# Larger chunks of adj in the middle of a streamed graph layer (adj @ dropout(x), residual, layer norm) on 8 cores

### Which function is being tuned?

```python
def reference(x, adj, L0_gnn_u):        # x, u: (8192, 64) f32; adj: (8192, 8192) f32
    keep = (u >= 0.1).astype(x.dtype)
    x_drop = x * keep / (1.0 - 0.1)
    y = x + jnp.matmul(adj, x_drop)
    m = jnp.mean(y, axis=-1, keepdims=True)
    v = jnp.var(y, axis=-1, keepdims=True)
    return (y - m) / jnp.sqrt(v + 1e-05)
```

### What does the change do?

Only the list of chunk sizes changes. The first group is read in 2 chunks of 4 tiles and 7 of 8 (rows of 8192 and 16384 bytes, 1 and 2 MB) in place of 16 chunks of 4. The second group is read in 5 chunks of 10 tiles, one of 6 and two of 4 (rows of 15360, 9216 and 6144 bytes) in place of 10 chunks of 6 and one of 4. The last group and the parts of x and u are the same. The host's layout of adj_chunks, the semaphores and the waits for used chunks all follow from this list.

```diff
-GROUPS = [(4, [4] * 16), (3, [6] * 10 + [4]), (1, [12, 12, 11, 9, 7, 5, 4, 3, 1])]
+GROUPS = [(4, [4, 4] + [8] * 7), (3, [10, 10, 10, 10, 10, 6, 4, 4]), (1, [12, 12, 11, 9, 7, 5, 4, 3, 1])]
```

### What did one profiled run look like?

How to read it: one execution, slowest core, us unless ns; L and a number is a source line. 1 busy time by engine, 2 the same in 40 slices (tenths; PEclk the granted TensorE clock), 3 DMA queues, 4 the chain that set the end, 5 groups by cost and what they waited for, 6 DMA issues and landing times.

```text
span 122.1 us, 956 instructions; the slowest of 8 cores (120.4 to 122.1 us)
## 1 busy us (share of the span) xinstructions
PE 72.3 (59%) x402; PEld 27.4 (22%) x402; DVE 17.7 (14%) x61; ACT 2.4 (2%) x6; POOL 1.4 (1%) x9
## 2 busy tenths in 40 slices
PE   0003963885162798666666648764776464977791
PEld 0001211121011022111111125221222221366690
DVE  0003122133031181000000103400000000053001
ACT  0000000000000000000000000500000000000001
POOL 4000000000000000000000000000000000000000
PEclk9999996579999558999999999999999999999999
DMA  2999999999999999999999999999999999999712
GB/s 48 282 258 305 321 310 354 336 354 345 345 356 337 350 333 357 330 352 330 336 349 333 320 359 335 365 326 329 344 332 323 322 360 335 316 355 324 283 40 85
DMA packets 6628, 38.07 MB, mean 312 GB/s; under 512 B 864, under 2 KB 1248, under 8 KB 3296
## 3 DMA queue, kind: packets, MB, share of 16 engines
q1 hardware_dynamic: 5328, 33.59, 82.4%
q10 hardware_dynamic: 1296, 4.42, 11.0%
HBM read 37.75 MB, written 0.26 MB: 311 GB/s over the span
## 4 chain that ended last, share of the span: by engine, by line
DMA 57%; SPq 34%; PE 5%; issue 1%; ACT 0%; DVE 0%
DMA adj_ring<-adj_chunks 57%; SPq L149 34%; PE acc L201 4%; PE back L237 1%; ACT squares L190 0%; DVE normed L291 0%; ACT std L194 0%; PE back L209 0%; DVE rstd L288 0%
## 5 line engine op out<-in xcount | busy, mean ns | idle before, releaser
L201 PE MATMUL acc<-adj_ring,x_and_u 128*64 128x512 f32 (+2 forms) x376 | 69.0, 506 | 46.4 <-DMA adj_ring<-adj_chunks 35.0
L201 PEld LDWEIGHTS acc<-adj_ring,x_and_u 128*64 128x64 f32 x376 | 24.3, 145 | 89.7 <-DMA adj_ring<-adj_chunks 58.6
L255 DVE SCALAR_TENSOR_TENSOR x_and_u<-x_and_u 128x512 f32<-128x512 f32 x8 | 5.5, 693 | 34.9 <-DMA x_and_u<-xu 34.9
L284 DVE COPY acc_sb<-acc 128x512 f32<-128x512 f32 (+2 forms) x3 | 1.5, 514 | 58.1 <-PE acc L201 58.1
L260 DVE TENSOR_SCALAR x_and_u<-x_and_u 128x512 f32<-128x512 f32 x8 | 3.4, 427 | 0.3
L185 ACT ACT_TABLE_LOAD x1 | 1.3, 1283 | 76.7 <-DVE mean_var L308 76.7
L209 PE MATMUL back<-twofold,acc_sb 128*128 128x64 f32 x14 | 2.0, 282 | 0.7 <-DVE acc_sb L284 0.7
L209 PEld LDWEIGHTS back<-twofold,acc_sb 128*128 128x128 f32 x14 | 1.7, 191 | 2.0 <-DVE acc_sb L284 1.4
L317 DVE TENSOR_SCALAR normed<-summed,mean_var,rstd 128x64 f32<-128x64 f32 x7 | 1.7, 310 | 0.1
L298 DVE TENSOR_TENSOR summed<-back,x_and_u 128x256 f32<-128x256 f32 (+1 forms) x2 | 0.8, 391 | 5.7 <-PE back L209 5.7
L237 PE MATMUL back<-centred,adj_ring 128*128 128x64 f32 x8 | 1.3, 281 | 0.0
(11 more groups left out here) (15 smaller groups left out, 3.2 us busy)
## 6 DMA issues: line engine op xcount, KB each, us to landing
adj_ring<-adj_chunks SPq DMA_DIRECT2D x16, 1024.0 KB, 37.5
adj_ring<-adj_chunks SPq DMA_DIRECT2D x10, 1152.0 KB, 37.1
x_and_u<-xu ACTq DMA_DIRECT2D x8, 512.0 KB, 24.2
adj_ring<-adj_chunks SPq DMA_DIRECT2D x3, 768.0 KB, 34.2
adj_ring<-adj_chunks SPq DMA_DIRECT2D x1, 704.0 KB, 33.3
adj_ring<-adj_chunks SPq DMA_DIRECT2D x1, 576.0 KB, 32.7
adj_ring<-adj_chunks SPq DMA_DIRECT2D x1, 448.0 KB, 30.3
adj_ring<-adj_chunks SPq DMA_DIRECT2D x1, 320.0 KB, 27.8
```

What stands on the lines that cost most here:

```text
L201: return nc.tensor.matmul(acc[g][half * D:(half + 1) * D, 0:cols], drop_tile(t), adj_ring[:, at:at + cols], start=first, stop=last)
L255: nc.vector.scalar_tensor_tensor(out=x_and_u[:, u_cols], in0=x_and_u[:, u_cols], scalar=P_DROP, in1=x_and_u[:, x_cols], op0=ALU.is_ge, op1 ...
L284: nc.vector.tensor_copy(acc_sb[:, 0:blocks * P], acc[g][:, 0:blocks * P]).then_inc(acc_copied, 1)
```

### How fast was the old version?

| | before |
|---|---|
| median of 3 runs | 124.13 us (123.43 to 124.14) |
| the profiled execution | 123.38 us |
| its span, slowest core (all cores) | 122.1 us (120.4 to 122.1) |
| TensorE busy | 72.3 us (59%), 402 matmuls |
| VectorE, ScalarE, GpSimd busy | 17.7, 2.4, 1.4 us |
| DMA packets, bytes, mean rate | 6628, 38.07 MB, 312 GB/s |
| adj chunks, first group | 16 of 1024 KB |
| adj chunks, second group | 10 of 1152 KB and one of 768 KB |
| issue to landing of an adj chunk of the first group, median | 37.5 us |

### Faster or slower?

Change in run time: +0.69%.

| | before | after |
|---|---|---|
| median | 123.83 us (122.72 to 124.24, 22 runs) | 124.56 us (123.78 to 126.09, 22 runs) |
| ratio, 95% interval | | 1.0069 (1.0046 to 1.0091) |
| the profiled execution | 123.38 us | 124.64 us |
| spans of the eight cores | 120.4 to 122.1 us | 119.6 to 123.3 us |
| DMA packets | 6628 | 5188 |

What follows compares the result with a forecast made beforehand. The prediction took the kernel to be bound by its DMA transfers, with bytes and tail unchanged. It counted a quarter of the 1.8 us that fewer rows could save at most, giving 123.7 us, 8 times in 10 between 122.0 and 125.2.

Steps and rivals of the forecast that it cites:

- the likeliest case: For the whole kernel's time: a change within 1%, given a chance of 0.50.
- a lower rate that had been counted at nothing: In the adj transfers: a rate falling as rows grow, as from 344 to 335 GB/s, left out of the 123.7 us.
- That DMA bounds the kernel and TensorE doesn't: Whole kernel: transfers set the time, with all 16 DMA engines busy; TensorE has 72.3 us of work in 122.1.
- The landing of 114.9 us: At the kernel's end: the last transfers of adj land then, and about 7 us of work follow.
- The tail: After the last adj landing: about 7 us of products, turning, normalising and store, which the change does not touch.
- That a larger row saves its fixed cost: In the adj transfers: 80 rows fewer on each engine save 1.8 us at most, of which a quarter was counted.
- The fixed part: In each row's transfer on one engine: a cost of about 23 ns.
- The term: In the adj transfers: the saving from fewer rows, a quarter of 1.8 us, counted as -0.45 us.
- That the rate is a shared limit which size does not move: In the adj transfers: size does not lift the rate; rows of 9216 bytes went at 338 and 335 GB/s.
- its rival: In the adj transfers: rows of 16384 bytes at 330 GB/s cost 1.8 us, giving 126.0; slower by over 1% had 0.17.
- That a part of x and u stays ahead of its tiles: In the first group: x and u land until about 60 us, not 43, a part still ahead of its eight adj tiles.

### Why was the prediction wrong?

The prediction was 123.7 us, 0.4 us less than the 124.13 us measured till then, with a range of 122.0 to 125.2. The kernel takes 124.56 us, 0.7% more than before beside it. The time lies in the range and within 1%, the likeliest case, but on the other side than was forecast. That it lies so near is in part luck: a lower rate that had been counted at nothing cost 0.30 MB by 60 us, and a faster stretch behind it, not foreseen either, won back two thirds of that.

- **The main cause.** The transfers of the first group grew from 1 to 2 MB, and these are fetched at a lower rate, with all DMA engines busy. From 20 to 60 us the cores moved 337.5 GB/s on average. The three kernels with 1 MB transfers there moved 340.6 to 344.5 GB/s (344.5 is the kernel before), the seven with larger ones 335.3 to 338.8. Against the mean of the three, 342.3, the change loses 0.19 MB for each core in 40 us, an estimate of 0.6 us at 340 GB/s. The runs show that it is this: with the large chunks in the first group alone the ratio to the kernel before was 1.0070 (1.0038 to 1.0103), with those of the second alone 1.0008 (0.9974 to 1.0042). With the same coarse waits of TensorE on transfers of 1 MB it was 1.0012 (0.9984 to 1.0040). With transfers of up to 4 MB, but rows of 8192 bytes as before, it was 1.0069 (1.0034 to 1.0104). The spans over 12 or more runs each say the same without a profile: the mean of the eight cores' spans was 0.47 us longer than before with the large chunks in the first group alone, 0.55 us with large transfers whose rows were cut to 8192 bytes or less, 0.82 us with transfers of up to 4 MB, and 0.07 us (0.12 either way) with transfers of 1 MB and coarse waits.
- **The smaller part: the cores drift apart.** With the large chunks in the first group alone the slowest core's span was, on top of that, another 0.33 us (0.10 to 0.56) further above the mean of the eight. Neighbouring cores ended 1.44 us apart (0.21 either way) where the kernel before had 0.80, and 1.71 us in the kernel of the change. With rows of 8192 bytes in the large transfers it was 0.82 and 0.85 us, as before. The kernel's time is that of its last core, so this counts in full.
- **That DMA bounds the kernel and TensorE doesn't: right.** TensorE's busy time rose from 72.3 to 76.8 us at a lower granted clock on the slowest core (0.79 against 0.84 from 20 to 60 us, 0.86 against 1.00 from 60 to 110 us), and this is not what cost time: with the same coarse waits on transfers of 1 MB the clock fell alike, to 0.79 from 0.85 on average of the cores from 20 to 60 us, and the ratio was 1.0012. The landing of 114.9 us that the prediction took for the last one is that of the transfer of nine tiles; the last landed at 118.1 us. The tail was the same all the same: 3.20 us of products, before 3.21.
- **That a larger row saves its fixed cost: the step that failed.** The fixed part was taken as 23 ns, from the mean times of rows of 4096 and 8192 bytes. But these means hold delays as well. The medians, which are also nearly the shortest times, are 159 ns for 4096 bytes, 309 for 8192 and 611 for 16384, so the fixed part is 159 - (309 - 159) = 9 ns. And it isn't what sets the time: the mean row of 8192 bytes takes 393 ns, 84 more than its median. Sixteen engines at their median would move an estimated 424 GB/s (16 rows of 8192 bytes in 309 ns), and they moved 337 to 345. So something outside the single engine holds them up; which, no run shows. With 1440 packets fewer the engines were busy for 114.1 us each, before for 113.9. The term was counted as -0.45 us, and there was nothing to be had.
- **That the rate is a shared limit which size does not move: right for the second group, wrong for the first.** This is the second step that failed: a loss of rate was counted at nothing. In the first group the rate fell to 337.5 GB/s. The prediction had this only as its rival, for another cause: 330 GB/s because of the larger rows, 126.0 us. The rival's direction was right and its size too large, and a larger row is not needed for it, since the loss came with rows of 8192 bytes too.
- **That a part of x and u stays ahead of its tiles: right.** They landed until 63.7 us in place of 42.9 on the slowest cores, and the last eight tiles of adj in the first group at 69.2 us, so no wait came of it. Beside rows of 16384 bytes the mean row of x and u took 219 ns, before 195. Whether their smaller share has a part in the loss is open: with x and u in rows of 8192 bytes they landed by 38 us and the first stretch stayed at 337.4 GB/s, yet the mean span was 0.18 us longer than before and not 0.47.
- **What was left out: a faster stretch behind, and the last core.** After 60 us the kernels with rows of 14336 or 16384 bytes in the first group ran faster, 338.9 to 340.3 GB/s against 336.5 to 337.3 in the others, whatever the second group was; the change so won back more than half of what it had lost (0.09 MB were missing at 110 us, after 0.30 at 60 us). Yet the eight spans went from 120.4 to 122.1 us apart to 119.6 to 123.3. In the large transfers with rows of 8192 bytes it was the other way round: no regain (0.30 and 0.35 MB missing at 110 us), but no drift of the cores either. On the slowest core the last of the sixteen landings of the last transfer came 3.0 us behind their mean, before 2.2 us; but with the large chunks in the second group alone, which cost no time, it was 2.7 us, so this is not shown to be a cause.

Open is why a transfer beyond 1 MB is slower in the first group and not in the second. x and u share the engines only in the first, and its rate is the higher one; no run took x and u away from large transfers. In the large transfers with rows of 8192 bytes the rows of one partition lie about 1 MB apart in DRAM, so the order of addresses changed with them. TensorE's waits were not coarsened to 16 tiles with small transfers. Padding the rows of 16384 bytes in DRAM and chunks of seven tiles both gave 1.003 (0.9995 to 1.0064 and 0.9996 to 1.0063), with the lower rate of the others and neighbouring cores 1.05 and 0.90 us apart; both intervals overlap that of the unpadded rows, so it isn't shown that they save time. Why gapless rows of 16384 bytes let the cores drift is open too. The rates are of one profile each on several chips, and among kernels with the same transfers in the first stretch they differ by 4 GB/s; the profile of the kernel before, at 123.38 us, was one of its faster executions (median 123.83).

### What carries over to other kernels?

When all sixteen engines are busy and rows are 8 KB already, don't count on larger rows and fewer transfers to save time: compare the mean time of a row with its median first. Where the mean is well above it (393 against 309 ns here), more than the engine's own cost sets the pace. Price a change of a transfer's size by the rate that it gets in its own stretch. For an effect below 1%, take the spans of all cores over many runs, split into the mean core and the slowest beyond it: single profiles of like kernels differed by as much as the effect (340.6 to 344.5 GB/s). Let a transfer cover all 128 partitions: with two transfers of 64 partitions in place of one the kernel took 154.91 us.

### What did the runs show of the hardware that had not been expected?

- Transfers of 1.8 to 4.2 MB in the first group ran at 335.3 to 338.8 GB/s where those of 1 MB had 340.6 to 344.5, though no engine was idle, whatever the size of their rows (8192 to 16384 bytes); in the second group they did not (336.8 against 336.9 GB/s).
- Two cores next to each other can get unequal rates in a stretch: 334 and 342 GB/s, ending at 123.3 and 119.6 us, with rows of 16384 bytes; with the kernel before they had 345 and 344. Over the runs neighbouring cores ended 1.71 us apart with the change, and 0.79 to 0.90 us with the kernel before on four chips.
- Transfers of up to 4 MB in the first group, with rows of 8192 bytes, made the mean core 0.82 us (0.66 to 0.98) later and did not let the cores drift apart.
- Transfers over 64 partitions ran at 213 GB/s on the mean core with all sixteen engines busy, and the kernel took 154.91 us.
